# Six-sublayer decoder on eight cores: expert sublayer entered and left tile by tile, second cross attention in 32-row and 32-column tiles, three smaller moves

## The chip, the cores and the metric

One Trainium2 chip, all eight NeuronCores; each runs the same program on its own quarter of one of two sequences. Time is the device time of the slowest core in microseconds.

## The reference

Two post-norm decoder layers on x of shape (2, 512, 128) in float32; every sublayer is x = layernorm(x + f(x)):

```python
x = _layernorm(x + _L0_attn_ref(x, ...))            # attention over the batch's two positions
x = _layernorm(x + _L0_xattn_ref(x, ctx_768, ...))  # 16 heads of 64 over 77 context rows
x = _layernorm(x + _L0_ffn_ref(x, ...))             # shared + 8 experts of 512, top 2
x = _layernorm(x + _L1_attn_ref(x, ...))            # gated delta recurrence, 4 heads
x = _layernorm(x + _L1_xattn_ref(x, ctx_768, ctx_768, ...))  # 16 heads of 8, 77 context rows
x = _layernorm(x + _L1_ffn_ref(x, ...))             # shared + 8 experts of 352, top 2
```

The second cross attention norms queries and keys, takes softmax over the 77 rows of each head and adds its output to the projected query.

## The kernel before, in words

A core holds four tiles of 128 rows; the last (OT = 3) is its own, the other three feed the recurrence, so after the recurrence only tile 3 goes on. Each engine has a program in the order in which it runs, and named semaphores tie them: what is queued behind a waiting instruction waits too. SyncE issues all loads in one queue; the weights of the last sublayer (`fw`) go into slots that free up when an earlier weight has been split (L404 to L410). Runs of matmuls on zeros, `keep_warm` (L1390), stand where TensorE would idle; their lengths are the tuple `W` (L61).

First cross attention (B). Eight units (tile x half of the heads). For unit i VectorE takes the row maxima (L1084), ScalarE the exponentials (L598), VectorE sums (L1090) and reciprocals (L1091), GpSimd multiplies (`weigh`, L432), TensorE transposes (`b_turn_unit`, L1501; L1497), ScalarE and VectorE copy the transposed weights out (L612, L1080), and `b_project` (L1520, L1533) takes ten products per tile. Beside that ScalarE rounds the first experts' weights to float16 (`high_c`) and VectorE forms the rest (`split_c`, L1063), by the table `BESIDE`. Then VectorE adds (L1071), takes statistics and norms all four tiles (`norm`, L901) with an inverse root of eight short steps (L839), TensorE transposes (`turn(F, res)`), ScalarE and VectorE split x in two float16 parts (`split_x` L623, `low_x` L1105).

Experts (C). Nine units of `c_hidden` (L1565, L1578: 12 matmuls of 512 columns) and `c_out` (L1582, L1591: 48 of 128 columns) on TensorE, gelu and rounding on ScalarE, `c_low` and the weighted sum `gather` (L1115) on VectorE. After the last one VectorE does statistics and means of four tiles and two inverse roots in one (`norm_twice`, L918), TensorE warms (W[5] = 22) and transposes z, ScalarE takes it as xT (L516). ScalarE rounds three of the last sublayer's weights meanwhile (L528, L535).

Recurrence (D). 16 chunks in 32- and 64-wide tiles of the array (`tile_position`); `d_new` (L1733) multiplies four heads on the same 32 rows into four column strips. ScalarE copies each transition (L739); the last one (14) stands behind `high_f(7)`. Ten products (L1674) lay the second cross attention's values out by head, 128 columns and 16 of ones (e_vb, 144 wide), as `e_kv` has them.

Second cross attention (E). Keys are spread to 10 blocks of 128 (16 heads x 77 = 1232 rows), each with nonzeros in few of the 128 rows of the contraction. Ten score products (L1878), three exponentials (L795), ten value products (L1891), the 16 sums in the columns of ones; reciprocal (L1332), product (L1333), transpose (L1894), copy (L799), output product (L1896), then two norms, each with a power on GpSimd (`root`, L425, L429).

```python
# PE, L1878 and L1891
for k in range(EK):
    ins = mm(ps[:, 3 + k // 4, 128 * (k % 4):128 * (k % 4) + 128], e_kT[:, 128 * k:128 * k + 128], e_q,
             start=True, stop=True)
...
    ins = mm(ps[:, 6, 0:144], e_pT[0:w, k, :], e_vb[0:w, k, :], start=(k == 0), stop=(k == EK - 1))
```

## Time and profile before

| | |
|---|---|
| median of 3 runs | 202.09 us (201.82 to 202.95) |
| the profiled execution | 202.79 us, slowest core's span 200.6 us |
| spans of the eight cores | 197.3 to 200.6 us |
| TensorE busy | 184.8 us (92%) |
| VectorE / ScalarE / GpSimd busy | 137.7 / 133.4 / 52.0 us |
| HBM read | 15.28 MB, 77 GB/s over the span |

The span runs from the first to the last instruction of a core; the device time holds 2.2 us more around it. TensorE's 92% include the warming matmuls (L1393, 40.0 us). The granted clock is 1.00 at 2.4 GHz and 0.50 at 1.2 GHz. A busy share over the whole span says little here, since each stage has its own limit: the chain of waits and the stretches are what to read.

### The profile page before, as it was taken

Reading aid. Unit: us, or ns where it says so; the run is one execution under the profiler, and the core shown is the slowest. Engines: PE = TensorE matmul, PEld = TensorE weight load, DVE = VectorE, ACT = ScalarE, POOL = GpSimd, SP = SyncE. Lnnn points to the kernel's source line nnn. Section 1 sums busy time; section 2 is a strip of 40 time slices with the busy share of each in tenths; the row PEclk is TensorE's granted clock in tenths of the full one; section 3 lists DMA queues with packets and bytes.
Section 4 is the critical chain, followed back from the end, with each engine's and each line's share of the span. In section 5 each row is a group of like instructions: output and inputs, shape, how many; then the busy total and the mean of one; then the engine's idle time right before and its main releaser. Section 6 shows DMA issues by size and latency. Waiting matters only on the chain.

```text
span 200.6 us, 5354 instructions; the slowest of 8 cores (197.3 to 200.6 us)
## 1 busy us (share of the span) xinstructions
PE 184.8 (92%) x2173; PEld 132.5 (66%) x2173; DVE 137.7 (69%) x402; ACT 133.4 (67%) x296; POOL 52.0 (26%) x51
## 2 busy tenths in 40 slices
PE   7999999899599999999999999899999998799891
PEld 2439885668584577667777955674987545649791
DVE  2826967986828489899999988996522455147974
ACT  2127889998741799998999997665445752506460
POOL 6400002424310000000050030500799435023371
PEclk9999999999979999999999999978999999999997
DMA  4999999304300000303039400000000000000000
GB/s 116 240 306 379 243 315 298 102 0 118 105 16 0 0 0 7 116 3 118 5 74 377 136 6 0 3 5 0 3 7 3 3 3 0 0 0 5 0 5 13
DMA packets 7376, 15.69 MB, mean 78 GB/s; under 512 B 1955, under 2 KB 4235, under 8 KB 7256
## 3 DMA queue, kind: packets, MB, share of 16 engines
q1 hardware_dynamic: 7352, 15.35, 24.7%
q8 instruction: 17, 0.28, 0.6%
q14 instruction: 7, 0.06, 0.1%
HBM read 15.28 MB, written 0.07 MB: 77 GB/s over the span
## 4 chain that ended last, share of the span: by engine, by line
PE 74%; DVE 14%; ACT 5%; issue 3%; POOL 2%; POOLq 0%; DVEq 0%; ACTq 0%
PE ps L1591 12%; PE ps L1578 12%; PE ps L1393 10%; PE ps L1689 5%; PE ps L1533 4%; PE ps L1489 3%; PE ps L1387 2%; PE ps L1497 2%; PE ps L1462 2%; PE ps L1674 2%; PE ps L1918 2%; PE ps L1766 1%; PE ps L1891 1%; PE ps L1878 1%; DVE hid L1361 1%
## 5 line engine op out<-in xcount | busy, mean ns | idle before, releaser
L1393 PE MATMUL ps<-warm 128*128 128x512 f16 (+1 forms) x155 | 40.0, 404 | 1.2 <-DVE warm L1023 1.2
L1393 PEld LDWEIGHTS ps<-warm 128*128 128x128 f16 x155 | 15.8, 106 | 18.4 <-issue 5.4
L1591 PEld LDWEIGHTS ps<-cwf,arena 128*128 128x128 f16 x432 | 24.8, 98 | 1.9
L1591 PE MATMUL ps<-cwf,arena 128*128 128x128 f16 x432 | 25.4, 219 | 0.0
L648 ACT ACTIVATE hid<-ps,fb 128x512 f32<-128x512 f32 x36 | 24.0, 688 | 2.2 <-PE ps L1578 1.8
L1126 DVE SCALAR_TENSOR_TENSOR arena<-hid,arena 128x512 f16<-128x512 f32 x36 | 23.2, 687 | 2.9 <-ACT arena L653 2.9
L429 POOL TENSOR_TENSOR rt<-rt,minus_half 128x1 f32<-128x1 f32 (+2 forms) x9 | 8.6, 950 | 64.3 <-DVE rt L1143 46.1
L1578 PE MATMUL ps<-arena,cwf 128*128 128x512 f16 x108 | 24.8, 379 | 0.0
L653 ACT ACTIVATE arena<-hid 128x512 f16<-128x512 f32 x36 | 21.8, 635 | 0.0
L435 POOL TENSOR_TENSOR arena<-arena,sm 128x616 f32<-128x616 f32 x8 | 9.7, 1216 | 38.4 <-DVE sm L1091 38.4
L1578 PEld LDWEIGHTS ps<-arena,cwf 128*128 128x128 f16 x108 | 10.3, 98 | 11.2
L598 ACT ACTIVATE arena<-ps,sm 128x77 f32<-128x77 f32 x64 | 15.1, 397 | 0.0
L1533 PE MATMUL ps<-arena 128*128 128x128 f32 (+1 forms) x80 | 10.6, 286 | 2.3 <-DVE arena L1080 2.3
L1115 DVE SCALAR_TENSOR_TENSOR pre<-ps,comb,pre 128x128 f32<-128x128 f32 x40 | 11.7, 343 | 1.1 <-PE ps L1591 0.7
L488 POOL TENSOR_TENSOR arena<-arena 128x1152 f16<-128x1152 f32 x5 | 11.7, 2364 | 2.2 <-ACT arena L535 2.2
L1533 PEld LDWEIGHTS ps<-arena 128*128 128x128 f32 (+1 forms) x80 | 10.1, 200 | 3.0 <-DVE arena L1080 2.7
L1918 PE MATMUL ps<-hid,arena 128*128 128x128 f16 x162 | 10.5, 219 | 0.9 <-DVE hid L1361 0.9
L1489 PE MATMUL ps<-arena,xT 128*128 128x308 f32 x32 | 10.6, 421 | 0.0
L528 ACT ACTIVATE arena<-arena 128x1152 f16<-128x1152 f32 x9 | 10.4, 1157 | 0.0
L1918 PEld LDWEIGHTS ps<-hid,arena 128*128 128x128 f16 x162 | 9.4, 98 | 1.5 <-DVE hid L1361 1.2
L1084 DVE TENSOR_REDUCE sm<-ps 128x8 f32<-128x616 f32 x8 | 6.4, 796 | 4.9 <-PE ps L1489 4.9
L502 POOL TENSOR_TENSOR hid<-hid 128x384 f16<-128x384 f32 x8 | 7.2, 914 | 8.9 <-ACT hid L809 8.9
(291 smaller groups left out, 351.2 us busy)
## 6 DMA issues: line engine op xcount, KB each, us to landing
arena<-in_fw SPq DMA_DIRECT2D x9, 576.0 KB, 4.4
arena<-in_cw SPq DMA_DIRECT2D x5, 512.0 KB, 18.6
hid<-in_cw SPq DMA_DIRECT2D x4, 512.0 KB, 10.5
wx<-in_wxkv SPq DMA_DIRECT2D x1, 768.0 KB, 8.0
tabs<-in_tabs SPq DMA_DIRECT2D x1, 764.0 KB, 17.9
wx<-in_wxq SPq DMA_DIRECT2D x1, 512.0 KB, 8.7
wx<-in_wxo SPq DMA_DIRECT2D x1, 512.0 KB, 9.3
rows<-in_rows SPq DMA_DIRECT2D x1, 452.0 KB, 16.4
```

The costliest lines, as they stand in the source:

```text
L488: nc.gpsimd.tensor_tensor(fw[:, 1, e, :], f_stage[:, e % FSLOTS, :], fw[:, 0, e, :], ALU.subtract).then_inc(s("f_split_pool"), 1)
L598: ins = nc.scalar.activation(unit(u)[:, j, :], score_ps(u)[:, j // UC, j % UC, :], ACT.Exp, bias=per_head(u, B_MAX)[:, j:j + 1])
L648: nc.scalar.activation(hid[:, g % 2, c, :], ps[:, c, :], ACT.Gelu_apprx_tanh, bias=fb1[:, g, c:c + 1], scale=1.0 / (XS * WS)).then_inc(s(" ...
L653: nc.scalar.activation(hp[:, g % 2, 0, c - 1, :], hid[:, g % 2, c - 1, :], ACT.Copy, scale=HS).then_inc(s("c_high"), 1)
L1115: ins = nc.vector.scalar_tensor_tensor(pre[:, t, :], y, by, pre[:, t, :], ALU.mult, ALU.add)
L1126: nc.vector.scalar_tensor_tensor(hp[:, g % 2, 1, c, :], hid[:, g % 2, c, :], HS, hp[:, g % 2, 0, c, :], ALU.mult, ALU.subtract).then_inc(s ...
L1393: mm(ps[:, bank, at:at + w], warm[:, 0:128], warm[:, 0:w], start=start, stop=True, skip_group_check=not start)
L1489: ins = mm(ps[:, bank, 0:UC * CTX], xT[:, 128 * t:128 * t + 128], b_z[:, o:o + UC * CTX], start=False, stop=True, skip_group_check=True)
L1533: ins = mm(ps[:, Y_BANK[t], 0:128], b_pT[0:w, k, :], b_vo[0:w, k, :], start=(k == 0), stop=(k == XK - 1))
L1578: ins = mm(ps[:, c, :], cw[:, p, g, 128 * c:128 * c + 128], xs[:, q, :], start=(i == 0), stop=(i == 2))
L1591: ins = mm(ps[:, 4 + g % 2, 128 * t:128 * t + 128], hp[:, g % 2, p, c, 128 * t:128 * t + 128], cw[:, q, g, F0 + D * c:F0 + D * c + D], sta ...
L1918: ins = mm(ps[:, 2 + 2 * (g % 2) + up, P * c:P * c + P], fw[:, p, g, o:o + P], f_xs[:, q, :], start=(i == 0 and c == 0), stop=(i == 2), sk ...
```

## The change

Into the experts: the sixth weight split (`split_c(5)`) leaves `BESIDE` and stands behind the last unit's sum and reciprocal; the last unit is weighed half by GpSimd, half by VectorE; six warming matmuls go ahead of the fifth product of tile 2's projection; tiles 0 to 2 are normed with a power on GpSimd, transposed into bank 4 and rounded on their own, tile 3 follows through bank 5. Out of the experts: the last expert's output products write four banks tile by tile, and VectorE sums and takes statistics per tile. Recurrence: `transition(14)` ahead of `high_f(7)`. Second cross attention: scores by `tile_position` over 32, 64 or 128 rows in two batches with two exponentials; values and sums come out transposed, in four strips of 32 columns, the sums by products with the head mask; no transpose and no copy after them.

```diff
-W = (19, 2, 4, 14, 8, 22, 4, 1, 19, 3, 3, 12, 8, 3, 17, 3, 0, 5, 2, 0, 3, 2, 4, 3, 3)
+W = (19, 2, 4, 5, 3, 18, 4, 1, 19, 3, 3, 12, 8, 3, 17, 3, 0, 5, 2, 0, 3, 2, 4, 3, 3, 6)
...
+        E_PLACE = {0: (3, 0), 3: (4, 0), 5: (5, 0), 8: (6, 0), 1: (0, 0), 6: (1, 0), 9: (2, 0), 2: (0, 1), 7: (1, 1), 4: (2, 1)}
+        E_POS = {k: n for n, k in enumerate((0, 3, 5, 8, 1, 2, 6, 7, 9, 4))}
...
-            for u in range(UNITS):
+            for u in range(UNITS - 1):
                 weigh(u)
+            weigh(UNITS - 1, UH // 2)
+
+            root(OT, rt[:, 0, 0:OT], rt[:, 2, 0:OT])
+            root(1, V_ONE, Y_ONE)
             root(1, K_SQ, K_ROOT, CTX)
-            pool.wait_ge(s("c_acc"), NE)
+            pool.wait_ge(s("c_acc"), NE - 1 + HT)
...
+            act.wait_ge(s("c_turned"), 1)
+            nc.scalar.activation(xs[:, 0, 0:P * OT], ps[:, TURN_BANK[F], 0:P * OT], ACT.Copy, scale=XS).then_inc(
+                s("c_x_high"), 1)
+            act.wait_ge(s("turned"), F + 1)
+            nc.scalar.activation(xs[:, 0, P * OT:S], ps[:, OWN_BANK, 0:P], ACT.Copy, scale=XS).then_inc(
+                s("x_high"), 1)
+            act.wait_ge(s("x_low"), 1)
...
+            transition(14)
             high_f(7)
-            transition(14)
...
-            for k in range(0, EK, 4):
-                w = min(4, EK - k)
-                act.wait_ge(s("e_sc"), k // 4 + 1)
-                nc.scalar.activation(e_pT[:, k:k + w, :].rearrange("p k n -> p (k n)"), ps[:, 3 + k // 4, 0:P * w],
-                                     ACT.Exp).then_inc(s("e_exp"), 1)
+            act.wait_ge(s("e_sc"), 1)
+            nc.scalar.activation(e_pT[:, 0:4, :], ps[:, 3:7, 0:P], ACT.Exp).then_inc(s("e_exp"), 1)
+            act.wait_ge(s("e_sc"), 2)
+            nc.scalar.activation(e_pT[:, 4:EK, :].rearrange("p (b k) n -> p b (k n)", b=3), ps[:, 0:3, 0:2 * P],
+                                 ACT.Exp).then_inc(s("e_exp"), 1)
...
-            BESIDE = {0: 0, 1: 1, 3: 2, 4: 3, 5: 4, 7: 5}
+            BESIDE = {0: 0, 1: 1, 3: 2, 4: 3, 5: 4}
...
+                if i == UNITS:
+
+                    dve.wait_ge(s("b_rs"), UNITS)
+                    q = slice(UH // 2, UH)
+                    nc.vector.tensor_tensor(unit(UNITS - 1)[:, q, :], unit(UNITS - 1)[:, q, :],
+                                            per_head(UNITS - 1, B_RS)[:, q].unsqueeze(2).to_broadcast([P, UH // 2, CTX]),
+                                            ALU.mult).then_inc(s("b_prob_dve"), 1)
+                    split_c(IN_B - 1)
...
+            link(ins)
+            means(0, OT)
+            apply(pre, res, root(rt[:, 2, 0:OT], nc.vector.tensor_scalar(rt[:, 0, 0:OT], bn2[:, 0:OT, 1], EPS, None,
+                                                                         ALU.add)), 0, OT, tell=True)
             b_add(OT)
             dve.wait_ge(s("b_yadd"), HT)
-            norm(pre, res, known=OT, tell=True)
+            link(stats(pre, OT, HT))
+            means(OT, HT)
...
+            y = root_one(bn2[:, OT, 1:2], EPS, ALU.add, lambda: low_x("c_x_high", 1, TURN_BANK[F], slice(0, P * OT), xs))
+            apply(pre, res, y, OT, HT, tell=True)
+            low_x("x_high", 1, OWN_BANK, slice(P * OT, S), xs).then_inc(s("x_low"), 1)
...
+            last_of_c(0)
+            last_of_c(1)
+            stats_of_c(0)
+            last_of_c(2)
+            stats_of_c(1)
+            last_of_c(3)
+            link(stats_of_c(2))
+            means(0, OT)
+            link(stats_of_c(OT))
+            means(OT, HT)
+            norm_twice(pre, res, z, known=True)
...
+            dve.wait_ge(s("e_sum"), 1)
+            link(nc.vector.reciprocal(e_den, ps[:, 3, 0:P]))
             dve.wait_ge(s("e_pv"), 1)
...
+            nc.vector.tensor_tensor(e_oT, ps[:, 7, 0:P], e_den, ALU.mult).then_inc(s("e_oT"), 1)
...
+                        if t == OT - 1:
+                            pe.wait_ge(s("b_exp"), UNITS - 1)
+                            keep_warm(W[25], 0)
...
-            keep_warm(W[3], 5)
-            turn(F, res)
...
+            pe.wait_ge(s("b_pT_act"), 2 * HT)
+            for t in range(OT):
+                ins = turn_f(t, TURN_BANK[F], t)
+            ins.then_inc(s("c_turned"), 1)
+            keep_warm(W[3], 6)
+            turn_f(OT, OWN_BANK, 0).then_inc(s("turned"), 1)
...
+                    for c in range(2):
+                        pe.wait_ge(s("c_low"), C0 * g + c + 1)
+                        for t in range(HT):
+                            pe.wait_ge(s("c_h"), C0 * g + t + 1)
+                            part(c, t, ps[:, t, 0:P], c == 0)
+                    pe.wait_ge(s("c_low"), C0 * g + C0)
                     for t in range(HT):
+                        for c in range(2, C0):
+                            ins = part(c, t, ps[:, t, 0:P], False)
+                        ins.then_inc(s("c_y"), 1)
...
+            for g, k in enumerate((0, 3, 5, 8)):
+                ins = e_scores(k, 32 * g, 32)
+            ins.then_inc(s("e_sc"), 1)
             pe.wait_ge(s("e_base"), 1)
+            e_scores(1, 0, 32)
+            e_scores(6, 64, 32)
+            e_scores(9, 96, 32)
+            e_scores(2, 0, 64)
+            e_scores(7, 64, 64)
+            e_scores(4, 0, 128).then_inc(s("e_sc"), 1)
...
+                for g, k in parts:
+                    q = slice(32 * g, 32 * g + 32)
+                    ins = mm(out[q, :], values[:, k, q], e_pT[:, E_POS[k], :], start=start, stop=stop,
+                             tile_position=(0, 32 * g), skip_group_check=True)
...
+            by_groups(sums, masks, FIRST, True)
+            by_groups(values, e_vb, FIRST, True)
+            pe.wait_ge(s("e_exp"), 2)
+            by_groups(sums, masks, SECOND, False)
+            by_groups(sums, masks, THIRD, False, True).then_inc(s("e_sum"), 1)
+            by_groups(values, e_vb, SECOND, False)
+            by_groups(values, e_vb, THIRD, False, True).then_inc(s("e_pv"), 1)
```

FIRST, SECOND and THIRD hold 4, 5 and 4 pairs of strip and block. e_vb, its copies and its mask product shrink from 144 to 128 columns.

## Rows read from the trace of the kernel before

**Rows 1.** Cores of the kernel before: span and mean granted clock.

```profile
core 0: 197.3 us, clock 0.995
...
core 7: 200.6 us, clock 0.976
```

**Rows 2.** Core 7 by stretch: PE, PEld, DVE, ACT, POOL busy, PEclk, DMA, GB/s.

```profile
55.00:56.00 1.00, 1.00 (x6) 0.70 (x4) 0.29 (x1) 0.00 (x0) 1.00 (x1) 0.50 0.26 106
134.00:136.00 2.00, 2.00 (x6) 0.74 (x5) 1.90 (x7) 2.00 (x9) 0.00 (x0) 0.50 0.00 0
```

**Rows 3.** Chain of waits, core 7: start us, us, what.

```profile
57.65 2.48 PE ps L1533 x20
...
66.23 1.29 PE ps L1578 x6
...
134.19 5.32 PE ps L1393 x19
...
175.48 0.50 PE ps L1896 x2
```

**Rows 4.** Core 0: its exponentials of the last unit, and two pieces of its chain.

```profile
51.38 1.90 ACT L598 ACTIVATE arena<-ps,sm 128x77 f32<-128x77 f32 x8
...
64.92 1.29 PE ps L1578 x6
...
132.12 4.10 PE ps L1393 x19
```

**Rows 5.** Timeline, core 7, end of the first cross attention: start us, us, engine, line, operation.

```profile
50.43 1.21 DVE L1066 SCALAR_TENSOR_TENSOR cwf<-arena,cwf 128x1024 f16<-128x1024 f32 x1
...
51.78 1.91 ACT L598 ACTIVATE arena<-ps,sm 128x77 f32<-128x77 f32 x8
...
53.40 1.85 PE L1533 MATMUL ps<-arena 128*128 128x128 f32 x12 [2.17 <-DVE arena L1080]
...
54.84 1.21 POOL L435 TENSOR_TENSOR arena<-arena,sm 128x616 f32<-128x616 f32 x1 [0.95 <-DVE sm L1091]
...
57.26 0.69 DVE L1080 COPY arena<-ps 128x512 f32<-128x512 f32 x1 [1.68 <-PE ps L1497]
```

**Rows 6.** Timeline, core 7, norm ahead of the experts.

```profile
63.01 1.11 DVE L893 TENSOR_SCALAR res<-pre,bn,rt 128x128 f32<-128x128 f32 x4
```

**Rows 7.** Timeline, core 7, seam behind the experts.

```profile
116.65 1.13 DVE L1115 SCALAR_TENSOR_TENSOR pre<-ps,comb,pre 128x128 f32<-128x128 f32 x4 [0.73 <-PE ps L1591]
...
122.64 0.78 ACT L516 ACTIVATE xT<-ps,cols 128x512 f32<-128x512 f32 x1 [0.46 <-PE ps L1387]
```

**Rows 8.** Timeline, core 7, end of the recurrence.

```profile
155.17 1.16 ACT L528 ACTIVATE arena<-arena 128x1152 f16<-128x1152 f32 x1
...
156.47 0.47 PE L1753 MATMUL ps<-arena,wx 32*32 32x64 f32 x30 [0.42 <-ACT cwf L739]
```

**Rows 9.** Timeline, core 7, second cross attention, and a reciprocal further on.

```profile
164.26 0.56 POOL L429 TENSOR_TENSOR rt<-rt,minus_half 128x1 f32<-128x1 f32 x1 [2.49 <-DVE rt L864]
...
168.90 2.47 PE L1878 MATMUL ps<-cwf 128*128 128x128 f32 x20 [0.46 <-ACT cwf L791]
170.06 0.60 ACT L795 ACTIVATE cwf<-ps 128x512 f32<-128x512 f32 x1 [1.31 <-PE ps L1878]
...
171.43 2.62 PE L1891 MATMUL ps<-cwf 128*128 128x144 f32 x20
...
174.15 0.26 DVE L1332 RECIPROCAL rt<-ps 128x16 f32<-128x16 f32 x1 [4.00 <-PE ps L1891]
...
185.49 0.20 DVE L1008 RECIPROCAL sm<-sm 128x8 f32<-128x8 f32 x1
```

**Rows 10.** Products in tiles of the array, core 7: timeline, and line L1733 by itself.

```profile
144.54 0.37 PE L1733 MATMUL ps<-arena 32*32 32x64 f32 x21
...
L1733 PEld LDWEIGHTS ps<-arena x120: 101/104/105, 144.5 to 155.1; 32*32 32x32 f32 x120
...
161.11 0.71 PE L1859 MATMUL ps<-wdo,wx 64*128 64x128 f32 x8
```

More of the change, by code:

```diff
@@ L899, in _ @@
             EPS = 1e-5
-            def norm(src, dst, t0=0, t1=HT, known=0, tell=False):
-                link(stats(src, t0 + known, t1))
-                means(t0, t1)
-                v, w, y = (rt[:, k, 0:t1 - t0] for k in range(3))
-                link(nc.vector.tensor_scalar(v, bn2[:, t0:t1, 1], EPS, None, ALU.add))
-                inv_sqrt(v, y, w)
-                return apply(src, dst, y, t0, t1, tell=tell)
             def norm_own(tell=True):
@@ L916, in norm_own, with norm_twice @@
                 return apply(pre, res, y, OT, HT, tell=tell)
-            def norm_twice(src, dst, dst2):
-                link(stats(src, 0, HT))
-                means(0, HT)
+            def norm_twice(src, dst, dst2, known=False):
+                if not known:
+                    link(stats(src, 0, HT))
+                    means(0, HT)
                 v, w, y = (rt[:, k, 0:2 * HT] for k in range(3))
@@ L1876, in _ @@
             pe.wait_ge(s("e_q"), 1)
-            for k in range(EK):
-                ins = mm(ps[:, 3 + k // 4, 128 * (k % 4):128 * (k % 4) + 128], e_kT[:, 128 * k:128 * k + 128], e_q,
-                         start=True, stop=True)
-                if k % 4 == 3 or k == EK - 1:
-                    ins.then_inc(s("e_sc"), 1)
-            pe.wait_ge(s("e_base"), 1)
-            mm(ps[:, 2, 256:384], ident[:, :], pre[:, OT, :], start=True, stop=False)
-            pe.wait_ge(s("e_vb"), len(VG))
@@ L1886, in _, with e_scores @@
-            for k in range(EK):
-                if k % 4 == 0:
-                    pe.wait_ge(s("e_exp"), k // 4 + 1)
-                w = min(128, EP - 128 * k)
-                ins = mm(ps[:, 6, 0:144], e_pT[0:w, k, :], e_vb[0:w, k, :], start=(k == 0), stop=(k == EK - 1))
-            ins.then_inc(s("e_pv"), 1)
-            pe.wait_ge(s("e_o"), 1)
-            nc.tensor.transpose(ps[:, 7, 0:P], e_o, ident[:, :]).then_inc(s("e_oT_ps"), 1)
+            def e_scores(k, rows, size):
+                bank, at = E_PLACE[k]
+                q = slice(rows, rows + size)
+                return mm(ps[:, bank, P * at:P * at + P], e_kT[q, P * k:P * k + P], e_q[q, :], start=True, stop=True,
+                          tile_position=(rows, 0))
@@ new lines, in _ @@
+            sums, values = ps[:, 3, 0:P], ps[:, 7, 0:P]
+            pe.wait_ge(s("e_exp"), 1)
+            by_groups(sums, masks, FIRST, True)
[5 more added lines that the diff above has]
+            by_groups(values, e_vb, THIRD, False, True).then_inc(s("e_pv"), 1)
+            mm(ps[:, 4, 0:P], ident[:, :], pre[:, OT, :], start=True, stop=False)
```

118 lines of the change are left out of this document (68 added, 50 removed).

## The prediction

> **What bounds the kernel now.** I read the spans of the cores first [rows 1]. The slowest, core 7, ends at 200.6 us; core 0, which runs the same program, at 197.3. The difference is TensorE's clock: on core 7 it was granted at 1.00 for nearly the whole span, but at 0.50 (1.2 GHz instead of 2.4) around 55 us and around 134 us [rows 2]. The second view is the chain of waits of both cores [rows 3, 4]. The 19 warming matmuls take 5.32 us on core 7 and 4.10 on core 0. They begin 2.07 us later on core 7 than on core 0 (134.19 against 132.12), where the first expert's matmuls began only 1.31 later (66.23 against 64.92). So 0.76 us goes just before the warming matmuls and 1.22 in them: the second fall costs 1.98 us. Of the 1.31, core 7 had 0.40 before the first fall (its last exponentials start at 51.78, those of core 0 at 51.38); the first fall costs 0.9.
>
> The chain is TensorE for three quarters of the span. Between the first expert's matmuls and the end of the expert loop, shortly before 116.65 [rows 7], it never waits, so that part only moves as a block. A gain can come from ahead of 66.23, from the seam behind the experts, from the recurrence's end, and from the second cross attention, where TensorE, ScalarE and VectorE take turns. The change touches all four.
>
> **Into the experts.** Now, TensorE idles 2.17 us ahead of the matmuls at 53.40, waiting for a VectorE copy; that copy stands behind the sixth weight split, 1.21 us at 50.43 [rows 5], and core 7's clock falls right behind this gap. The change moves the split behind the last sum and puts six warming matmuls into the gap. In the unit before the last, sum and copy then come 0.8 us earlier, the copy ends at 52.6, and six warming matmuls from 51.2 on, at 0.216 each (4.10/19 on core 0), end at 52.5: the gap is filled. Last unit: its exponentials still end at 53.69, its sum and reciprocal at 54.75. GpSimd weighs half of it: 1.21 us for all [rows 5], so 0.6 at best and 1.2 at worst; I take 0.8, to 55.6. VectorE's half, 308 elements, is 0.4 us (1024 take 1.21), to 55.2; then the split, to 56.4; a sum into pre and statistics, 0.5, to 56.9; the copy (0.69), to 57.6. It is hardly earlier than now: the split that left one wait now stands in another. TensorE transposes from 55.6 on, does four of ten products, and waits for the copy; six more at full clock (0.22 each) end at 59.1, where now it is 60.13 (57.65 + 2.48) [rows 3]. So the first fall goes (0.9) and little else does. VectorE then norms the three finished tiles while TensorE multiplies: statistics and means 0.8, GpSimd's power 0.56 [rows 9] with 0.2 of hand-over, three tiles at 0.28 (1.11 for four) [rows 6], to about 60.0. For the last tile there are an add of 0.3 (it is queued behind the three), statistics 0.3, mean and addition 0.4, power 0.65, norm 0.35: 62.1. One transpose 0.35 and three warming matmuls 0.65: the experts start at 63.1. Now all four tiles go through one inverse root of eight small VectorE steps, norms from 63.01 on, four transposes and eight warming matmuls. **66.23 becomes 63.1: -3.1 us.** The rounding of x for three tiles (0.5 on each engine) hides behind the last tile's norm; without that cover it costs 0.5. SyncE's second load of last-layer weights waits for the moved split and leaves about 5 us later, and those queued behind it wait for later splits anyway; its rounding comes over 20 us after, so it costs nothing. GpSimd's queue gets two short powers between the last weighing and a key norm that is due much later: nothing.
>
> **Out of the experts.** The last expert's products finish tile by tile, and four sums and four statistics (now all behind 116.65) can start up to 1.0 us before TensorE's end. But VectorE is at the expert before until 0.73 us before that [rows 7], so I count 0.7 less 0.2 for extra hand-overs. And ScalarE, which takes the transposed tile at 122.64, had been idle only 0.46 us: six roundings of later weights end at 122.2, and they move with the block, not with VectorE. **-0.4 us**, whatever VectorE saves beyond; the shorter run of warming matmuls (18) ends before the tile is there, so it adds nothing. The new waits on the hidden activations of the last expert are met: they stand 1 us back.
>
> **Small ones.** Ten value products shrink from 144 to 128 columns: 2.62 against 2.47 for ten [rows 9], **-0.15**, on the path because the warming matmuls follow them. The transition copy comes ahead of a 1.16 us rounding; TensorE waited 0.42 for it [rows 8], but the next step also needs VectorE's state, which comes at about the same time, so half of it counts: **-0.2**. The rounding then ends 0.5 later, still ahead of the outputs.
>
> **Second cross attention.** Now: ten score products 2.47 from 168.90, three exponentials, ten value products 2.62 to 174.05, reciprocal, product, transpose, copy, and the last product at 175.48 [rows 3, 9]. In the new order there are four score products on a quarter of the rows each, six more in three rounds, two exponentials, 13 sums and 13 values with a quarter of the columns each, no transpose and no copy. What tiles of the array do side by side is shown: 64-row products, two abreast, took 0.71 for eight passes, where 8 x 0.1235 would be 0.99; and 21 passes of 32-row, 32-column tiles, among them four column tiles on the same rows, took 0.37 in all [rows 10]. Tiles of full height and 32 columns are not shown; bounds are all four abreast and one after the other, and I take the first as rows 10 are nearest. First scores to 169.35, exponential (0.60) to 170.0; second scores to 170.3 with 0.1 for each change of tile shape; exponential of 768 elements, 0.85, to 171.15. The first eight sums and values hide under it. The other 18 fall three deep on one strip, twice: 6 rounds of 0.25: sums at 172.1, values at 172.85. The reciprocal is new: 128 elements instead of 16. 8 take 0.20 and 16 take 0.26 [rows 9], so 0.0075 us each: 1.1 us as an upper end, 0.3 as a lower; I take 1.05: 172.15 to 173.2. Product 0.3; the last matmul at 173.55. **-1.9 us** (ends: -2.3, and +1.8 if all passes follow each other: 16 from 170.3 and 36 more at 0.1235 end at 176.7, the last matmul at 177.2).
>
> **Sum.** 3.1 + 0.4 + 0.15 + 0.2 + 1.9 = 5.75. The profiled execution took 202.79 with a span of 200.6, so 197.0; it was 0.70 above the median of 202.09, from which it would be 196.3. As the faster runs may have lacked the first fall on their slowest core, which is part of my sum, I say 196.6.
>
> **Rivals.**
> (a) The second fall is gone from all cores: -1.9, 194.7. For: everything behind the experts moves against the clock's phase. Against: six of eight cores escaped it in this profile, and the slowest of eight still had it; nothing of the change stands in that stretch but shorter products. 0.13.
> (b) A new fall, in the thinner matmuls of the second cross attention or in the 1.1 us of idling before the last unit: 3.4 us at half clock costs up to 1.7: 198.3. For: small tiles, with VectorE's reciprocal as a pause of 1 us. Against: the recurrence runs for 7 us on 32- and 64-wide tiles at a clock of 1.00. 0.20.
> (c) The tiles run one after the other: +1.8 instead of -1.9, 200.3. 0.12; with a fall too, 202, no change: 0.04.
> (d) Slower: the passes on full-height tiles share their rows, so no weight load overlaps the pass before. A load of 32 columns takes 0.104 [rows 10], a pass 0.1235: 52 x 0.2275 = 11.8 from 170.3, last matmul at 182.6, +7.1 instead of -1.9: 205.6. It decides from 0.165 us per pass on (52 of them then eat the other 3.85 us). Against: four column tiles on one set of rows in rows 10. 0.04.
> The Trainium skill, TensorE: Matmul & The Clock Gate, Part 3, has a rule that speaks for (d): weight loads overlap running matmuls only where the row group differs. By that rule the 26 new products would lose their prefetch; the recurrence, with 21 passes in 0.37, does not show such a loss [rows 10].
> (e) Into the experts, the last tile's norm queues behind the other three and most of the 2.2 us beyond the fall is lost: 198.3. Against: the add waits only until 60.0. 0.05.
>
> **Numbers.** My forecast 0.42, (a) 0.13, (b) 0.20, (c) 0.12 + 0.04, (d) 0.04, (e) 0.05. The range 194.5 to 199.1 holds forecast, (a), (b) and (e), and the forecast's own bounds (reciprocal 0.3 to 1.1, weighing 0.6 to 1.2, +-0.8). A measurement of this kernel tells 0.5% (1.0 us) from no change; beyond it faster 0.92, within 0.04, slower 0.04.
>
> **What would show it.** Right: no 0.5 clock near 55 us on any core; experts start 3 us earlier; the gap from the last expert product to ScalarE's take of the turned tile 0.4 shorter; score products to last matmul 4.6 us instead of 6.6; a reciprocal of about 1 us. Wrong: column-tiled passes over 0.12 apart, a 0.5 clock around 170, or the ten products still ending at 60.

## The result and the profile after

The changed kernel takes 196.44 us (median of 4 runs, 195.66 to 197.24) against 202.28 for the kernel before, measured beside it (4 runs): a ratio of 0.9727, 95% interval 0.9693 to 0.9761. The profiled execution took 195.66, with a span of 193.7.

The first view is again the cores. Before, they lay between 197.3 and 200.6 [rows 1]; now they lie within 0.6 us:

```profile
core 0: 193.6 us, clock 0.994
core 1: 193.5 us, clock 1.000
core 2: 193.7 us, clock 0.998
...
core 4: 193.1 us, clock 0.997
```

**Into the experts**, core 2, timeline (start us, us, engine, line, operation, idle time before and what ended it):

```profile
50.83 1.46 PE L1428 MATMUL ps<-warm 128*128 128x512 f16 x6
51.53 1.90 ACT L605 ACTIVATE arena<-ps,sm 128x77 f32<-128x77 f32 x8
52.36 1.60 PE L1573 MATMUL ps<-arena 128*128 128x128 f32 x12
54.53 0.48 DVE L1094 TENSOR_TENSOR arena<-arena,sm 128x308 f32<-128x308 f32 x1
54.57 0.99 POOL L439 TENSOR_TENSOR arena<-arena,sm 128x308 f32<-128x308 f32 x1 [1.73 <-DVE sm L1089]
54.92 1.72 DVE L1064 SCALAR_TENSOR_TENSOR cwf<-arena,cwf 128x1024 f16<-128x1024 f32 x1
...
56.96 0.67 DVE L1078 COPY arena<-ps 128x512 f32<-128x512 f32 x1
57.69 1.49 PE L1573 MATMUL ps<-arena 128*128 128x128 f32 x11 [0.30 <-DVE arena L1078]
58.47 0.85 POOL L433 TENSOR_TENSOR rt<-rt,minus_half 128x3 f32<-128x3 f32 x1 [2.90 <-DVE rt L1106]
59.35 0.86 DVE L901 TENSOR_SCALAR res<-pre,bn,rt 128x128 f32<-128x128 f32 x3 [0.96 <-POOL rt L433]
60.13 0.28 DVE L1069 TENSOR_TENSOR pre<-ps,pre 128x128 f32<-128x128 f32 x1
```

and the end of that stretch in its chain of waits:

```profile
62.54 0.65 PE ps L1428 x3
63.19 0.86 PE ps L1626 x4
```

The first expert matmul stands at 63.19 where it stood at 66.23 [rows 3]. The six warming matmuls sit where TensorE idled 2.17 us [rows 5]. The split now takes 1.72 us instead of 1.21, and it begins while GpSimd's half of the weighing runs. The last tile's sum (60.13) begins when the three norms (59.35) are through, although its products had ended at 59.2.

**Out of the experts and the recurrence.** In the kernel before VectorE begins its norm behind the experts at 121.10 and ScalarE takes the turned tile at 122.64 [rows 7]; now, on core 2, the norm begins at 117.65, ScalarE ends its roundings at 119.12 and takes the tile at 119.19. First the norm of core 7 before, then core 2 now:

```profile
121.10 1.12 DVE L893 TENSOR_SCALAR z<-pre,bn,rt 128x128 f32<-128x128 f32 x4
```

```profile
117.65 1.11 DVE L901 TENSOR_SCALAR z<-pre,bn,rt 128x128 f32<-128x128 f32 x4
117.95 1.17 ACT L542 ACTIVATE arena<-arena 128x1152 f32<-128x1152 f32 x1
...
119.19 0.78 ACT L523 ACTIVATE xT<-ps,cols 128x512 f32<-128x512 f32 x1
```

From the norm to the take it is 1.54 us in both, so the tile comes earlier by what VectorE saves ahead of its norm.

Behind the value products TensorE's warming row now ends before VectorE is ready (core 0):

```profile
129.65 4.27 PE L1428 MATMUL ps<-warm 128*128 128x512 f16 x19
134.13 1.87 PE L1753 MATMUL ps<-arena,cwf 64*64 64x96 f32 x40 [0.21 <-DVE cwf L1306]
```

**Second cross attention**, core 2:

```profile
163.56 1.57 PE L1944 MATMUL ps<-cwf 32*128 32x128 f32 x20 [0.46 <-ACT cwf L795]
164.12 0.60 ACT L797 ACTIVATE cwf<-ps 128x512 f32<-128x512 f32 x1 [0.70 <-PE ps L1944]
...
165.16 0.81 ACT L799 ACTIVATE cwf<-ps 128x768 f32<-128x768 f32 x1 [0.45 <-PE ps L1944]
...
166.02 0.57 PEld L1966 LDWEIGHTS ps<-cwf,tabs 128*32 128x32 f32 x18 [0.59 <-ACT cwf L799]
166.02 0.73 PE L1966 MATMUL ps<-cwf,tabs 128*32 128x128 f32 x17 [0.33 <-ACT cwf L799]
...
166.99 0.96 DVE L1368 RECIPROCAL cwf<-ps 128x128 f32<-128x128 f32 x1 [2.19 <-PE ps L1966]
...
168.33 0.49 PE L1983 MATMUL ps<-we,cwf 128*128 128x128 f32 x2 [0.39 <-DVE cwf L1370]
```

From the first score product to the last product 4.77 us, where it was 6.58 [rows 3, 9]. The nine sums take 1.0 us from the end of the exponentials (165.97) to the reciprocal.

Core by core, the span falls into stretches whose lengths repeat within 0.05 us when nothing disturbs them. I read them from the timelines of all eight cores, here and in every experiment, since a stretch shows a tenth of a microsecond where a run's time scatters by one (each stretch ends where an instruction of the next begins):

| stretch | before | after |
|---|---|---|
| A: last unit's exponentials to first expert matmul | 13.4, on five cores 14.2 to 14.5 | 11.5 on all |
| B: to the norm behind the experts | 55.03 | 54.64 |
| C: to the recurrence's first product in 64-row tiles | 16.35 to 16.8, two cores 18.3 | 16.30 to 16.39 |
| D: to the recurrence's last norm | 25.4 | 25.07 on five cores, 25.2 to 25.5 on three |
| E: to the next norm (second cross attention) | 14.50 | 12.69 |
| F: to the last norm | 18.87 | 18.87 |

### The profile page after: what moved, and what is told of

Same layout as the page of the kernel before. It is cut to its first block, busy times and chain, and to the rows that moved or that the text cites. A ratio compares the mean times of both kernels' runs of the same rounds, so it can differ in the third digit from the quotient of the medians.

```text
span 193.7 us, 5390 instructions; the slowest of 8 cores (193.1 to 193.7 us)
## 1 busy us (share of the span) xinstructions
PE 177.9 (92%) x2192; PEld 127.3 (66%) x2192; DVE 138.6 (72%) x396; ACT 132.9 (69%) x296; POOL 52.8 (27%) x53
## 4 chain that ended last, share of the span: by engine, by line
PE 64%; DVE 21%; ACT 6%; issue 4%; POOL 3%; POOLq 0%; DVEq 0%; ACTq 0%
PE ps L1637 12%; PE ps L1626 12%; PE ps L1428 7%; PE ps L1753 5%; ACT arena L605 3%; PE ps L1524 2%; PE ps L1422 2%; PE ps L1497 2%; PE ps L1573 2%; DVE hid L1290 2%; PE ps L2005 2%; PE ps L1830 2%; POOL rt L433 2%; DVE cwf L1064 1%; DVE sm L1088 1%
## 5 line engine op out<-in xcount | busy, mean ns | idle before, releaser
L1428 PE MATMUL ps<-warm 128*128 128x512 f16 (+1 forms) x143 | 35.5, 389 | 1.2 <-DVE warm L1021 1.2
L433 POOL TENSOR_TENSOR rt<-rt,minus_half 128x1 f32<-128x1 f32 (+3 forms) x11 | 10.0, 905 | 58.1 <-DVE rt L1156 37.3
L1637 PE MATMUL ps<-cwf,arena 128*128 128x128 f16 x432 | 25.4, 219 | 0.0
L1428 PEld LDWEIGHTS ps<-warm 128*128 128x128 f16 x143 | 14.1, 103 | 15.1 <-issue 2.6
L439 POOL TENSOR_TENSOR arena<-arena,sm 128x616 f32<-128x616 f32 (+1 forms) x8 | 9.5, 1187 | 37.9 <-DVE sm L1089 37.9
L1130 DVE SCALAR_TENSOR_TENSOR pre<-ps,comb,pre 128x128 f32<-128x128 f32 x36 | 10.6, 342 | 0.4 <-PE ps L2019 0.2
L1573 PEld LDWEIGHTS ps<-arena 128*128 128x128 f32 (+1 forms) x80 | 9.6, 191 | 1.7 <-DVE arena L1078 1.4
L1335 DVE TENSOR_TENSOR arena<-ps,arena 128x64 f32<-128x64 f32 x14 | 3.1, 224 | 9.3 <-PE ps L1830 9.3
```

Source lines behind the costliest of these rows:

```text
L433: nc.gpsimd.tensor_tensor(y, v, minus_half[0:rows, 0:1].to_broadcast([rows, n]), ALU.pow).then_inc(s("v_root"), 1)
L1428: mm(ps[:, bank, at:at + w], warm[:, 0:128], warm[:, 0:w], start=start, stop=True, skip_group_check=not start)
L1573: ins = mm(ps[:, Y_BANK[t], 0:128], b_pT[0:w, k, :], b_vo[0:w, k, :], start=(k == 0), stop=(k == XK - 1))
L1637: ins = mm(out, hp[:, g % 2, p, c, 128 * t:128 * t + 128], cw[:, q, g, F0 + D * c:F0 + D * c + D], start=(first and i == 0), stop=(c == C0 ...
```

## The experiments

**1 to 4: one part undone.** Each of the first four is the changed kernel with one part left out or put back. *no_six* has no warming matmuls in TensorE's idle time:

```diff
-W = (19, 2, 4, 5, 3, 18, 4, 1, 19, 3, 3, 12, 8, 3, 17, 3, 0, 5, 2, 0, 3, 2, 4, 3, 3, 6)
+W = (19, 2, 4, 5, 3, 18, 4, 1, 19, 3, 3, 12, 8, 3, 17, 3, 0, 5, 2, 0, 3, 2, 4, 3, 3, 0)
```

*old_entry* has the lines of the kernel before for the sixth split, the weighing, the norm and the rounding of x (W[3] = 14, W[4] = 8, W[25] gone):

```diff
-            BESIDE = {0: 0, 1: 1, 3: 2, 4: 3, 5: 4}
+            BESIDE = {0: 0, 1: 1, 3: 2, 4: 3, 5: 4, 7: 5}
...
-            weigh(UNITS - 1, UH // 2)
...
+            norm(pre, res, known=OT, tell=True)
```

*old_seam* has the last expert's products in one bank again, its sums and statistics behind them, W[5] = 22, and the old order of the last transition:

```diff
-            transition(14)
             high_f(7)
+            transition(14)
```

*old_cross* has the second cross attention of the kernel before: ten score and ten value products on the whole array, values 144 wide, three exponentials, transpose and copy:

```diff
+                ins = mm(ps[:, 6, 0:144], e_pT[0:w, k, :], e_vb[0:w, k, :], start=(k == 0), stop=(k == EK - 1))
...
+            nc.tensor.transpose(ps[:, 7, 0:P], e_o, ident[:, :]).then_inc(s("e_oT_ps"), 1)
```

> The changed kernel without the six warming matmuls ahead of the fifth product of tile 2. My theory: the gap of about 1.5 us near 51 us is what drops the clock a few us later, so the fall near 55 us is back on most of the cores (it was there on 5 of 8 before), each such core takes 0.9 us longer from its last exponentials to the first expert matmul (12.4 instead of 11.5), and the slowest core and the time are 0.5 to 1.0 us longer than the changed kernel's 196.4. Rival one: the shorter idle before the copy (the copy comes 0.9 us earlier than in the kernel before) has already removed the fall: 11.5 on all cores, 196.4, and the six matmuls are worth nothing. Rival two: they hold TensorE back, and without them it is 0.1 to 0.3 us faster.

> The changed kernel with the whole part into the experts undone (sixth split in its old place, one norm for four tiles, whole last unit weighed by GpSimd, no six warming matmuls); everything behind the first expert matmul is the changed one. My theory: exponentials to first expert matmul is 13.4 without and 14.3 us with the clock fall, as in the kernel before, and the time is 2.0 to 3.0 us longer than the changed kernel: 198.4 to 199.4. Rival: the entry's gain is only partly kept at the end, since later stages wait for ScalarE's or SyncE's own work; then the time is less than 1.5 us longer though the stretch is 1.9 to 2.8 us longer.

> The changed kernel with the seam behind the experts undone (last expert's products in one bank, sums and statistics behind them, two rows of 22 warming matmuls) and the last transition copy back behind the 1.16 us rounding. My theory: first expert matmul to the norm behind the experts takes 55.03 instead of 54.64 (+0.4), start of the recurrence to its last norm 0.2 to 0.35 longer, time 0.6 to 0.7 longer: 197.1. Rival: ScalarE's roundings set the end of the seam in either form, so that it gains nothing (+0.0), and the 0.4 seen in the trace came from the clock or from the earlier start; then 196.7.

> The changed kernel with the second cross attention undone (ten score products and ten value products on the whole array, 144 columns, three exponentials, transpose and copy). My theory: between the two norms it takes 14.5 instead of 12.69 us and the ten products of values by head 0.1 to 0.15 longer, so the time is 1.9 us longer: 198.4. Rival: the recurrence's trailing work of ScalarE or GpSimd makes up part of it, and it is under 1.5.

| | time, us | ratio to before | what the stretches show |
|---|---|---|---|
| no_six | 196.83 | 0.9753 (0.9701 to 0.9804) | A 11.50 on all cores, no clock fall on any |
| old_entry | 202.51 | 1.0016 (0.9983 to 1.0049) | A 13.38 on seven cores; C 18.3 to 20.3 on all eight |
| old_seam | 197.64 | 0.9792 (0.9741 to 0.9844) | B 55.03, D 25.42 to 25.66, F 19.13 |
| old_cross | 198.12 | 0.9817 (0.9765 to 0.987) | E 14.50, C 16.30 to 16.37 |

*no_six*: rival one holds. With the six warming matmuls gone TensorE idles, on all eight cores, for

```profile
52.14 1.58 PE L1573 MATMUL ps<-arena 128*128 128x128 f32 x12 [1.47 <-DVE arena L1078]
```

(core 7), and none of them loses its clock. In the kernel before, the same idle time was 2.17 on all of them [rows 5] and five did. So the fall stays away without the six matmuls; rival one would put it down to the copy's coming earlier. One profile of eight cores does not prove that, as idle time of 2.17 us did not always bring the fall. *old_entry* and *before_less_12* (below) have it on all their cores too, and lost the clock there on one core of eight each (*old_entry*, core 0, which kept it):

```profile
53.23 1.60 PE L1555 MATMUL ps<-arena 128*128 128x128 f32 x12 [2.17 <-DVE arena L1081]
```

In all that is 7 of 24 cores behind 2.17 us, and none of 8 behind 1.47. The timed executions point the same way, though a core's mean clock does not say where it fell: it was under 0.992 on 67 of 104 cores of the kernel before, on 4 of 32 of the changed kernel and on 2 of 32 of *no_six*.

*old_cross* and *old_seam* come out near their sizes: 198.12 where 198.4 was expected, and 197.64 where it was 197.1. The old seam costs 0.39 in B and, against an undisturbed core, 0.35 in D. It costs 0.26 in F besides, which I had not expected: one of VectorE's instructions there starts 0.36 later, with nothing in the trace that it waited for. I did not pursue that. *old_cross* costs 1.8 in E and nothing in C, although its values are 144 columns wide again.

*old_entry* is the surprise. Undoing the entry costs 6 us and not 2 to 3: the whole of the change's gain. A is as on an undisturbed core of the kernel before; the rest is in C. Core 0, timeline of TensorE, then the stretches (PE, PEld, DVE, ACT, POOL busy, PEclk, DMA, GB/s):

```profile
125.99 1.68 PE L1689 MATMUL ps<-wd,xT 128*128 128x256 f32 x7
128.03 0.48 PE L1689 MATMUL ps<-wd,xT 128*128 128x256 f32 x1 [0.37 <-issue]
...
129.63 3.59 PE L1712 MATMUL ps<-e_kv,spread 77*128 77x128 f32 x20 [0.62 <-ACT arena L706]
```

```profile
128.00:130.00 2.00, 1.35 (x37) 0.93 (x38) 1.79 (x10) 1.32 (x3) 1.35 (x2) 1.00 0.04 12
130.00:132.00 2.00, 2.00 (x16) 1.94 (x15) 1.86 (x7) 0.98 (x2) 0.00 (x0) 0.74 0.00 0
132.00:134.00 2.00, 2.00 (x9) 1.39 (x9) 1.90 (x6) 1.17 (x5) 0.00 (x0) 0.50 0.00 0
```

The clock goes to 0.50 just behind two idle times, and stays there through the value products and the warming row; all eight cores have it, and on seven of them C is 19.9 to 20.3, where core 7 of the kernel before had 18.3. The second of the two idle times waits for ScalarE. The first is "issue": seven of eight products in a row are through, the eighth waits for nothing that the profile shows.

**5: the first fall by itself.** The kernel before, with TensorE's idle time filled.

```diff
                     if k == 4:
+                        if t == OT - 1:
+                            pe.wait_ge(s("b_exp"), UNITS - 1)
+                            keep_warm(9, 0)
                         pe.wait_ge(s("b_pT_dve"), t + 1)
```

> The kernel before with one addition: nine warming matmuls ahead of the fifth product of tile 2, where TensorE idles 2.17 us for VectorE's copy. My theory: the clock fall near 55 us goes from all cores, from the last exponentials to the first expert matmul takes 13.4 on all of them instead of up to 14.5, and the slowest core gains 0.9 us where it had the fall: 201.2 to 201.8 against 202.3. Rival: the fall comes from the second pause (about 1.2 us before the last unit's transposes) as well, and stays on some cores: then no difference.

A is 13.4 on every core: the first fall is gone, as expected. But the time is 205.21 us, ratio 1.0142 (1.0083 to 1.0202): slower. C takes back more than the 0.9: each of the eight cores shows this there (core 0; then what its DMA queues moved between 124.4 and 125.7, one packet for instructions, and between 125.5 and 126.9, nothing):

```profile
124.42 1.24 PE L1647 MATMUL ps<-wx 32*32 32x32 f32 x123 [0.26 <-ACT wx L686]
126.89 0.25 PE L1647 MATMUL ps<-wx 32*32 32x32 f32 x5 [1.23 <-issue]
```

```profile
DMA packets 1, 0.02 MB, mean 13 GB/s; under 512 B 0, under 2 KB 0, under 8 KB 0
...
q8 instruction: 1, 0.02, 4.4%
```

```profile
DMA packets 0, 0.00 MB, mean 0 GB/s; under 512 B 0, under 2 KB 0, under 8 KB 0
```

128 tiny products run at 0.01 us each; after 123 of them TensorE stops for 1.23 us (0.80 to 1.51 over the cores), in the midst of one loop, on one line. On core 0 the clock stays up and C is 17.65 instead of 16.37; on three cores it falls as well (C 18.8, 19.0, and 22.2 on core 7, whose span is 204.4).

**Where the stop is.** In the kernel before core 7 stopped for 0.27 us after three of the eight products of L1651, behind the same loop of 128:

```profile
128.50 1.24 PE L1651 MATMUL ps<-wd,xT 128*128 128x256 f32 x5 [0.27 <-issue]
```

From start to start these products follow each other at 0.22 us; the fourth comes late, by 0.16 to 0.55 us, on seven of the eight cores. Nine matmuls more ahead of it (*before_warm*), and it stops after 123 of the 128: nine earlier, since five of the loop, one transposition and three products lie between. In *old_entry*, which has four matmuls fewer ahead than the kernel before (18 instead of 22 in W[5]), it stops after seven: four later. So the stop stands at one place in TensorE's stream of instructions, and whatever is put in ahead moves the work against it. I counted what the trace has of TensorE ahead of the stop: 1098 matmuls and 38 waits in the kernel before and in *before_warm*, 1098 and 39 in *old_entry*. With a weight load for each matmul that is instruction 2234 or 2235 each time.

What is waited for is the next block of the stream. The instruction packet is not under way during the stop: on core 0 of *before_warm* it runs from 124.53 to 125.45, TensorE stops at 125.66 and goes on at 126.89, 1.44 us behind the packet's end. The same distance, 1.3 to 1.6 us, lies between the packet's end and TensorE's going on at every stop of over 0.2 us in *before_warm*, *old_entry* and the kernel before, whether the stop is 0.27 or 1.51 long. The whole of the changed kernel has (core 0; queue, packets, MB, share)

```profile
q8 instruction: 17, 0.28, 0.6%
```

so 16 KB each. TensorE waits when it reaches the border sooner than that behind the packet, so the wait depends on how fast the block before is used up. In the changed kernel the border lies among the 32 tiny products, right behind a wait for ScalarE, and C is 16.30 to 16.39.

**6 and 7: the place in the stream alone.** The changed kernel has twelve matmuls fewer ahead of this stretch than the kernel before. I put it back to the old place, and the kernel before to the new one.

*shift_12*, the columns of the first warming row kept:

```diff
-            keep_warm(W[0], 7)
+            keep_warm(7, 7)
+            keep_warm(24, 7, w=256)
```

*before_less_12*, the first warming row shortened:

```diff
-W = (19, 2, 4, 14, 8, 22, 4, 1, 19, 3, 3, 12, 8, 3, 17, 3, 0, 5, 2, 0, 3, 2, 4, 3, 3)
+W = (7, 2, 4, 14, 8, 22, 4, 1, 19, 3, 3, 12, 8, 3, 17, 3, 0, 5, 2, 0, 3, 2, 4, 3, 3)
```

> The changed kernel with twelve more matmuls, and the same number of columns, in the warming row at the very start (7 of 512 and 24 of 256 columns instead of 19 of 512); nothing else differs, but each later instruction of TensorE stands twelve matmuls (24 instructions) further along in its stream, where it stood in the kernel before. Theory: the stream is loaded block by block, and the 0.3 to 0.7 us of 'issue' between the query products near 128 us of the kernel before, which the changed kernel lacks, is a wait for such a block; it comes back after the third of the eight products at the same count of matmuls (number 1098), the second clock fall comes back on 2 or more of the 8 cores, their stretch from the norm behind the experts to the recurrence takes 18.3 instead of 16.3, and the time is 197.5 to 199.5. Rival: the gap and the fall depend on when the stretch runs, not on the place in the stream; then nothing changes: 196.4, no gap.

> The kernel before with 7 instead of 19 warming matmuls at the very start, so that the place in TensorE's stream is that of the changed kernel from there on. Theory: no 'issue' gap near 128 us, no second clock fall on any core, norm to recurrence 16.3 to 16.4 on all cores; the time falls from 202.2 to about 200.5 (the first fall stays). Rival: the place in the stream is worth nothing, or the idle time at the start costs the same again: 202 or more.

The gap follows the place. It comes back in *shift_12* behind the second product (core 1; one matmul earlier than in the kernel before, with 1097 matmuls and 40 waits ahead of it, which is instruction 2234 again), and is gone in *before_less_12*, where all eight products run through (core 3):

```profile
125.07 1.46 PE L1716 MATMUL ps<-wd,xT 128*128 128x256 f32 x6 [0.21 <-issue]
...
127.64 2.67 PE L1739 MATMUL ps<-e_kv,spread 77*128 77x128 f32 x20 [0.62 <-ACT arena L707]
```

```profile
128.04 1.89 PE L1651 MATMUL ps<-wd,xT 128*128 128x256 f32 x8
```

The clock does not follow it as I had expected. *shift_12* has the stop on all eight cores (the third product is late by 0.24 to 0.64) and lost the clock on one only (core 3, C 17.9), the one whose stop was the shortest. It took 197.01 us, 0.9733 (0.9673 to 0.9793), not to be told from the changed kernel; one of its four executions took 200.21, with one core at a mean clock of 0.971. *before_less_12* still lost it on two cores (17.9), which had no stop there, and took 203.19, 1.006 (1.0017 to 1.0103), because its cores begin the last unit's exponentials about 1 us later (52.3 to 53.4 instead of 51.3 to 51.9): the warming row at the start is worth that much. So the stop is neither needed for the second fall nor does it bring it by itself; that it contributes is likely from *old_entry*, but not shown. Counted over all profiles, the second fall was on 2 of 8 cores in the kernel before, 3 with the nine matmuls, 8 in *old_entry*, 2 in *before_less_12*, and on 5 of the 80 cores of the ten kernels with the new entry, the changed one among them (0 of its 8). What sets *old_entry* apart from *shift_12*, which has the same two waits in C, is that its stop is mostly longer (the product after it is late by 0.50 to 1.08 us against 0.24 to 0.64) and stands one product and 32 tiny ones ahead of the other wait instead of six products and 32 tiny ones. Whether that is the reason was not tried.

**8: do column strips run side by side?**

```diff
-                for g, k in parts:
+                for g, k in sorted(parts):
...
-            by_groups(sums, masks, SECOND, False)
-            by_groups(sums, masks, THIRD, False, True).then_inc(s("e_sum"), 1)
+            by_groups(sums, masks, SECOND + THIRD, False, True).then_inc(s("e_sum"), 1)
```

> The changed kernel with one difference: the 18 last passes of the second cross attention are issued strip by strip (two or three passes in a row on the same strip of 32 columns) instead of four neighbours on four strips. My theory: neighbours on different strips run side by side, and a pass behind one of its own strip waits for it; the nine sums then take about 6 steps instead of 3, and the last product comes 0.5 to 1.5 us later. Rival: passes go at the rate at which they are issued, whatever strip they are on, and then nothing changes (within 0.1).

The rival holds: from the end of the exponentials to the reciprocal 1.06 us here and 1.02 there, stretch E 12.73 and 12.69 (one execution, 197.31 us). Core 2 of *strips_in_line*:

```profile
164.75 0.81 ACT L799 ACTIVATE cwf<-ps 128x768 f32<-128x768 f32 x1 [0.45 <-PE ps L1944]
...
166.62 0.96 DVE L1368 RECIPROCAL cwf<-ps 128x128 f32<-128x128 f32 x1 [2.23 <-PE ps L1966]
```

Two or three products in a row on one strip cost as much as neighbours on four.

**9 and 10: the split and GpSimd.** In the changed kernel the split waits for something. Both move it out of the way, one by its place, one by taking GpSimd's half away.

*split_before*:

```diff
-            BESIDE = {0: 0, 1: 1, 3: 2, 4: 3, 5: 4}
+            BESIDE = {0: 0, 1: 1, 3: 2, 4: 3, 5: 4, 8: 5}
...
-                    split_c(IN_B - 1)
```

*own_weigh*:

```diff
-            weigh(UNITS - 1, UH // 2)
...
-                    q = slice(UH // 2, UH)
-                    nc.vector.tensor_tensor(unit(UNITS - 1)[:, q, :], unit(UNITS - 1)[:, q, :],
+                    nc.vector.tensor_tensor(unit(UNITS - 1), unit(UNITS - 1),
```

> The changed kernel with the sixth weight split moved again: in front of the last unit's sum (VectorE idles 1.16 us there) instead of behind its share of the weighing. My theory: the split then fills that pause, the last copy of the transposed weights starts at about 56.2 instead of 56.96, the norm of the three tiles and all behind it comes 0.6 to 0.8 us earlier, the first expert matmul comes 0.6 to 0.7 earlier (10.9 instead of 11.5 from the last exponentials), and the time is 195.8. Rival one: the split delays the last sum by up to 0.3, and the gain is 0.3 or less. Rival two: the last tile's products on TensorE set the start, so the gain is what TensorE waited for the copy, 0.3.

> The changed kernel with the last unit weighed by VectorE alone (616 elements) and not at all by GpSimd. Theory: in the changed kernel the sixth split took 1.72 us instead of 1.21 since it waits until GpSimd's half (0.99 us) is over; without that half it takes 1.21 again, VectorE's own weighing 0.8 to 0.85, the six transposes start 0.2 earlier, the last copy 0.2 earlier, and the experts 0.0 to 0.2 us earlier. Rival: the split is slow for another reason (ScalarE or a transfer beside it), stays at 1.7, and the copy comes 0.3 later.

Without GpSimd's half the split takes 1.22 us again; moved ahead of the last sum it takes 1.71 once more, and now it is GpSimd's weighing of the unit before that it meets (*own_weigh*, core 3; *split_before*, core 0):

```profile
54.20 0.80 DVE L1092 TENSOR_TENSOR arena<-arena,sm 128x616 f32<-128x616 f32 x1
54.92 1.22 DVE L1063 SCALAR_TENSOR_TENSOR cwf<-arena,cwf 128x1024 f16<-128x1024 f32 x1
```

```profile
51.72 1.22 POOL L439 TENSOR_TENSOR arena<-arena,sm 128x616 f32<-128x616 f32 x1 [2.67 <-DVE sm L1089]
52.31 1.71 DVE L1064 SCALAR_TENSOR_TENSOR cwf<-arena,cwf 128x1024 f16<-128x1024 f32 x1
```

In the changed kernel and in *split_before* the split ends 1.08 us behind GpSimd's instruction (56.64 and 55.56, 54.02 and 52.94), which is its own length less 0.13: it makes hardly any progress until GpSimd is through. On core 0 the other splits of the kernel before, the changed one and these two, with no GpSimd instruction beside them, take 1.21 to 1.23. The Trainium skill, GPSIMD Engine Reference, Specifications, says that GpSimd shares its SBUF interfaces with VectorE, in contention with VectorE's instructions that have two SBUF inputs; the split is one, and the rows agree. A is 11.31 in *own_weigh*, 0.19 less, as its theory had it, and 11.24 in *split_before*, 0.26 less: its first rival, with the last sum delayed by 0.5. The times, 197.35 (one execution) and 196.49, 0.9722 (0.9679 to 0.9765), cannot be told from the changed kernel's.

**11 and 12: a better entry.** *entry_2* has both edits of the last two, and the three tiles' statistics, means and power ahead of the last copy:

```diff
+                if u == UNITS - 1:
+                    dve.wait_ge(s("b_yadd"), t)
+                    link(stats(pre, t - 1, t))
+                    means(0, OT)
+                    ins = nc.vector.tensor_scalar(rt[:, 0, 0:OT], bn2[:, 0:OT, 1], EPS, None, ALU.add)
+                    y3 = root_begin(rt[:, 2, 0:OT], ins)
                 if u >= 0 and u % 2 == 1:
                     dve.wait_ge(s("b_turn_ps"), 3 * t + 2)
```

*entry_2_shift* is the same with four matmuls more ahead of the recurrence:

```diff
-W = (19, 2, 4, 5, 3, 18, 4, 1, 19, 3, 3, 12, 8, 3, 17, 3, 0, 5, 2, 0, 3, 2, 4, 3, 3, 6)
+W = (19, 2, 4, 7, 3, 20, 4, 1, 19, 3, 3, 12, 8, 3, 17, 3, 0, 5, 2, 0, 3, 2, 4, 3, 3, 6)
```

> The changed kernel with the sixth split ahead of the last unit's sum, the last unit weighed by VectorE alone, and the statistics, means and GpSimd's power of the first three tiles ahead of the last copy of the transposed weights instead of behind it. Theory: the norm of the three tiles is over before the last product is, the last tile's sum no longer queues behind it, and the first expert matmul comes 1.0 to 1.3 us earlier than in the changed kernel (10.3 instead of 11.5 from the last exponentials): 195.3. Rival: the power holds up the copy or the split holds up the sum, and not more than 0.4 is left: 196.1.

> The kernel with the reordered entry and four more matmuls ahead of the recurrence (warming rows of 7 and 20 instead of 5 and 18, both inside idle time), which moves the block borders of TensorE's stream by four matmuls. In the recurrence of the changed kernel some cores show 'issue' gaps of 0.3 to 0.6 us that come and go from core to core (0.0 to 1.3 us in all), and the kernel with the old seam, four matmuls further on, had almost none. Theory: recurrence to its last norm takes 25.1 on nearly all cores instead of 25.1 to 26.4, and the median is 0.3 to 0.7 below that of the same kernel without the four. Rival: the gaps are contention by the other cores' loads and stay: same time within 0.2.

*entry_2* brings A to 10.65 on all cores, 0.85 less, between the theory's 1.0 to 1.3 and the rival's 0.4; its last tile's sum now waits for TensorE and not behind the norms (core 2):

```profile
57.92 0.86 DVE L905 TENSOR_SCALAR res<-pre,bn,rt 128x128 f32<-128x128 f32 x3 [0.37 <-POOL rt L433]
...
59.25 0.29 DVE L1073 TENSOR_TENSOR pre<-ps,pre 128x128 f32<-128x128 f32 x1 [0.47 <-PE ps L1580]
```

The time is 196.05 us, 0.9699 (0.9653 to 0.9745), which the runs cannot tell from the changed kernel's 0.9727. Its profile says why: the fastest core ends at 191.8 (193.1 in the changed kernel), but the slowest at 193.7, where it did before. Stretch D is 25.07 on three cores and up to 26.3 on others (core 7):

```profile
149.81 0.46 PE L1824 MATMUL ps<-arena,wx 32*32 32x64 f32 x27
151.18 0.30 PE L1824 MATMUL ps<-arena,wx 32*32 32x64 f32 x5 [0.91 <-issue]
```

the same kind of stop, at another border of the stream. Four matmuls more did not mend it: *entry_2_shift* took 196.2, 0.971 (0.9659 to 0.9762), with D from 25.07 to 25.55 on seven cores, and 27.7 on core 6, where the stop was 0.95 and the clock fell right behind it (0.74, then 0.50 in its stretches from 150 on). The theory fell. The stop went with the stream, after 27 of the 64 products of L1824 in *entry_2* and after 23 in *entry_2_shift*, so the rival, contention alone, does not place it either; why its length differs so from core to core is open. With the old seam the same shift had shown almost no such stops. There TensorE still waited for the last transition shortly ahead of that border:

```profile
150.89 0.47 PE L1777 MATMUL ps<-arena,wx 32*32 32x64 f32 x30 [0.42 <-ACT cwf L743]
```

and such a wait gives the block time to arrive. That is my reading; no run took the wait away by itself.

## Why the prediction was right

The forecast was 196.6 us; 196.44 was measured. The sizes of the large parts held; that the sum came out within 0.2 us is in part luck, as one large step (the second fall) missed and a small one (the value products) came to nothing. By its own steps:

- **Into the experts, -3.1.** Chain against chain, 66.23 became 63.19: -3.0. Of it the first fall is 0.9 (A on core 7 was 14.3 where an undisturbed core had 13.4), 1.9 is the shorter stretch, and 0.25 is that core 2's last exponentials begin that much earlier than core 7's did. The size held, two reasons did not. The fall stays away without the six warming matmuls too (*no_six*), so the sum did not need them. And the split beside GpSimd's half takes 1.72, not 1.21; the copy still ended at 57.63 (57.6 was forecast), since the sum and the statistics around it took less than the 0.5 allowed.
- **Out of the experts, -0.4.** B is 0.39 shorter, but not by the bound named. Norm to take is 1.54 us before and after, so VectorE's saving of 0.39 sets it, where 0.5 was forecast; ScalarE, whose last rounding ends 0.07 ahead of its taking the tile, would have been the bound only beyond that.
- **Value products, -0.15.** Nothing: C is 16.30 to 16.37 with 144 columns (*old_cross*) and 16.30 to 16.39 with 128. VectorE, not the warming row, ends the stretch.
- **Transition, -0.2.** An undisturbed core gains 0.35, but on some cores stops at a border of the instruction stream take 0.1 to 1.3 us back. Over the kernels with the new order the slowest core gains nothing that can be shown.
- **Second cross attention, -1.9.** E is 1.81 shorter. Exponentials 0.60 and 0.81 (0.60 and 0.85), reciprocal 0.96 (1.05), first score to last product 4.77 (4.65). The picture behind it was wrong where it gave each strip its own pace: *strips_in_line* shows the passes going at the rate of issue. Of the rivals' 0.1235 or 0.2275 us per pass there is no trace: the nine sums, two passes each, run in 0.73 (17 of the 18 are in the trace), with 18 weight loads in 0.57 beside them, on shared rows. The rule of the Trainium skill (TensorE: Matmul & The Clock Gate, Part 3) that spoke for rival (d) does not show in these rows.
- **Second fall, assumed to stay.** This is the step that missed: the clock near 134 us was put down as lost on the slowest core. In the profile it is kept on all cores (C 16.30 to 16.39 instead of 18.3), so the profiled execution gained 7.1 us where 5.75 was the sum; rival (a) had this at 0.13. The sum of the parts on undisturbed cores is 1.9 + 0.4 + 0.35 + 1.8 = 4.45; most of the rest is the falls, 0.9 and 1.98. Why the second fall stays away is open: the place of the block border does not decide it (*shift_12*, *before_less_12*). That the median still came out at the forecast is partly because some of the timed executions have a core with a lower clock (0.988 and 195.3 us in the slowest of the four, against 192.8 to 194.7 for the others), as the kernel before had; in which stretch those clocks fell the times do not say.

*old_entry* shows what this means for adding parts up. Its A is 1.9 longer than the changed kernel's, and its time is 6 us longer; 3.6 of that is in stretch C, most of it clock, some 70 us behind the edit.

## What to carry to other kernels

Read stretches on all cores, not only the total: of the four parts here each could be told to 0.05 us by its stretch, while the slowest of eight cores moved by a clock fall or a stop for instructions that belongs to none of the parts. A stretch of hundreds of tiny matmuls is where the instruction stream ran dry here; any matmul added or removed ahead of it, warming ones too, shifts the stop, so a time that gets worse after a harmless addition should be looked up under "issue" first. Before a warming row is kept, try it without.

## What was not expected of the hardware

- TensorE's instructions arrive in packets of 16 KB (17 in an execution). In and behind a loop of 128 products of 0.01 us each the wait for one was up to 1.5 us, at the same place in the stream in four kernels, and ended 1.3 to 1.6 us behind the packet; in the recurrence it was 0.0 to 0.95, differing from core to core.
- 2.17 us of idle TensorE were followed by half clock on five of eight cores in one kernel and on one of eight in each of two others; 1.47 us on none of eight.
- VectorE's split (two SBUF inputs) took 1.72 instead of 1.21 us where GpSimd's instruction was running when it came up, twice at different places.
- Products on 32-column strips cost nearly the same whether neighbours share a strip or not: 1.06 and 1.02 us for nine.
